# Cross-attention kernel: the non-transpose pieces of a step moved into one row behind its second pair of score matmuls

## The chip, the cores and the metric

One core of a Trainium2 chip runs the whole kernel. The metric is the device time of one execution in microseconds, the median of three runs. Beside it stands one execution taken by the hardware profiler, from which all rows below come.

## The reference

What has to be computed, cut to its core (4 batches, 512 queries, 504 text keys and 8 image keys, 20 heads of 16):

```python
q = _split_heads(hidden_states @ w_q, HEADS)
k = _split_heads(text @ w_k, HEADS)
v = _split_heads(text @ w_v, HEADS)
out_text = _merge_heads(_sdpa(q, k, v))
mask_ip = _ip_mask(bbox, B, S, hidden_states.dtype)
k_ip = _split_heads(ip_h @ w_k_ip, HEADS)
v_ip = _split_heads(ip_h @ w_v_ip, HEADS)
out_ip = _merge_heads(_sdpa(q, k_ip, v_ip, mask=mask_ip))
out = (out_text + IP_SCALE * out_ip) @ w_out + b_out + residual
```

## The kernel before

Each engine has its own instruction list, written out by hand, and semaphores between them. The work of a batch is 20 steps of 4 slots: step `s` is a group of four heads (`s // 4`) and a quarter of the keys (`s % 4`), and slot `j` is one head of the group. TensorE (PE) does in every step

- four score matmuls `st` (L681, into two banks `st_bank`, alternating), each turned into probabilities `P` by one exp on ScalarE (ACT, L858);
- four matmuls `mx` (L695, into two banks `mx_bank`, alternating), which compute scores the other way round for the group that comes six steps later (`LEAD`), and of which VectorE (DVE, L961) takes the maxima of the rows;
- `pv`, the four products of the probabilities of the step before with the values (L708, four narrow matmuls side by side);
- one to four "pieces" (`piece`), parts of the projections of the next batch, of the output of the last one, and of the image attention. The tables `FIRST` (batch 0), `MIDDLE` (batches 1 and 2) and `FINAL` (batch 3) say which pieces a step has.

`st` and `mx` stand in two quads of a step, slots 0 and 1 and slots 2 and 3: st, mx, st, mx. The `st` of a slot waits until the exp two slots earlier has read its bank, the `mx` of a slot until the maximum two slots earlier has been taken. So the first quad of a step waits for the exps and maxima of the second quad of the step before, and the second quad for those of the first. In batch 3 `st` has four banks instead of two, because the banks of the pieces are lent to it, and there `early` is 0 before the change already.

Some work of ACT and DVE stands between the exps and maxima. It is put there by the function `ends_of`: the drain of a piece's bank comes behind slot 3 of the step in which the piece ends, or behind slot 1 of the next step where it is the last piece of its step. Other work stands at fixed slots: on ACT the exp of the image scores behind slot 0 of step 12 (L885) and the copy of the output behind slot 1 of every fourth step (L868); on DVE a sum over the image scores behind slot 0 of step 13 (L1034), and copies of the values (`lay_values`, L973) behind slot 0 of step 1 of the later batches and behind slots of steps 17 to 19.

Piece kinds that the text names: `q` and `k` (L579, L584: 512 columns), `v` and `f` (L594, L639: 320 columns), `mt` (L599: the transposed maxima, one short transpose), `ipk` (L609) and `ipt` (L617, L618). The trace shows each full float32 matmul as two records, so one piece of `q`, `k`, `v` or `f` is "x2". "Lead" below is nothing of the code's `LEAD`.

Of the kernel before, what the change touches and what calls it, by code (L numbers as in the profile page):

```python
# [5 lines left out]
def cross_attention_kernel(  # L6
# [130 lines left out]
    def steps_of(b):  # L137
        return FIRST if b == 0 else FINAL if b == B - 1 else MIDDLE

    def pieces_of(steps):  # L140

        begun, found = {}, []
        for step in steps:
            found.append([])
            for kind, i, n in step:
                for _ in range(n):
                    c = begun.get((kind, i), 0)
                    begun[kind, i] = c + 1
                    found[-1].append(((kind, i), c))
        return found  # L150
# [14 lines left out]
    def batch_of(task, b):  # L165

        if task[0] == "kip":
            return 0
        if task[0] in ("q", "k", "qk", "v", "ipk", "ipt") or task == ("mt", 0):
            return b + 1  # L170
        return b - 1 if task[0] in ("pt", "oip", "f") else b
# [43 lines left out]
    with ctx:  # L215
# [344 lines left out]
        def _(pe):  # L560
# [102 lines left out]
            def st(b, s, j):  # L663

                g, kt = s // NT, s % NT
                h = g * GH + j
                i = UNITS * b + s * SLOTS + j
                if kt == 0 and j == 0:
                    pe.wait_ge(m_rows, 16 * (NG * b + g + 1))
                last = b == B - 1  # L670
                if last and s == 0 and j >= 2:
                    pe.wait_ge(work_free[j - 1], LENT[j - 1])
                elif last and s == WIDE and j >= 2:
                    pe.wait_ge(mx_read, UNITS * (b + 1))
                elif last and s > 0:
                    pe.wait_ge(exp_done, i - 3)
                elif i >= 2:
                    pe.wait_ge(exp_done, i - 1)
                bank = bank_of_st(b, s, j)
                at = j % 2 * HALF  # L680
                nc.tensor.matmul(bank[0:KT, :], kst[at:at + SR + 1, h // 2, kt * KT:(kt + 1) * KT].bitcast(f32r),  # L681
                                 qst[at:at + SR + 1, h // 2, :].bitcast(f32r),
                                 start=True, stop=True).then_inc(st_done, 1)

            def mx(b, u, j):

                g, n = u // NT, u % NT
                h = g * GH + (j ^ 1)
                i = UNITS * b + u * SLOTS + j
                if n == 0 and j == 0 and g % 2 == 0:  # L690
                    pe.wait_ge(stacked[g // 2], 16 * FILLS * (b + 1))
                if i >= 2:
                    pe.wait_ge(mx_read, i - 1)
                at = h % 2 * HALF
                nc.tensor.matmul(mx_bank[j % 2][:, 0:T], qst[at:at + SR, h // 2, n * QT:(n + 1) * QT].bitcast(f32r),  # L695
                                 kst[at:at + SR, h // 2, :].bitcast(f32r),
                                 start=True, stop=True).then_inc(mx_done, 1)
# [14 lines left out]
            def before(b, s):  # L712
                if s > 0:
                    pv(b, s - 1)
                elif b > 0:
                    pv(b - 1, STEPS - 1)

            def iteration(b):
                has_next = b < B - 1
                pieces = pieces_of(steps_of(b))  # L720
                for s in range(STEPS):
                    u = s + LEAD
                    for first in range(0, SLOTS, 2):
                        for j in (first, first + 1):
                            st(b, s, j)
                            if u < STEPS:
                                mx(b, u, j)
                            elif has_next:
                                mx(b + 1, u - STEPS, j)
                        if first == 0:  # L730
                            before(b, s)

                            early = 2 if pieces[s] and pieces[s][0][0][0] == "mt" else 1
                            if not has_next:
                                early = 0
                            for which, c in pieces[s][:early]:
                                piece(which, c, batch_of(which, b), b)
                    for which, c in pieces[s][early:]:
                        piece(which, c, batch_of(which, b), b)
# [20 lines left out]
            for b in range(B):  # L760
                iteration(b)
# [524 lines left out]
```

## Time and profile before

| | us |
|---|---|
| median of 3 runs | 421.24 |
| lowest, highest | 421.19, 425.94 |
| the profiled execution | 422.32 |
| its span, from first to last instruction | 420.5 |
| PE busy in the span | 406.0 |
| DVE busy | 270.1 |
| ACT busy | 219.7 |

The span is what the rows of the trace add up to; 1.8 us of the profiled execution lie around it. A timeline row gives the start in us from the span's start, the duration in us, the engine, the line, the operation, out<-in with the array rows and columns for a matmul, shapes, how many alike were merged, and in brackets how long the engine was idle before and what released it. The end of a PE record is modelled and overlaps the next start by about 0.07 us, so that lengths on PE are read from start to start.

### The profile page before, as it was taken

What the parts mean: (1) busy time and instruction counts of PE and PEld (TensorE: products, weight loads), DVE (VectorE), ACT (ScalarE), POOL (GpSimd) and SP (SyncE); (2) the same over time, 40 slices, a digit from 0 to 9 for tenths busy, and PEclk for the clock granted to TensorE, in tenths of its full rate; (3) what the DMA queues carried; (4) which work ended last, traced back from release to release, by engine and by line L of the source; (5) the groups of instructions that cost most, each with busy time, mean ns of one, the idle gap of its engine ahead of it and who ended that gap; (6) DMA issues with size and microseconds to landing.
All of it is one profiled execution on the core that took longest, in us unless ns stands there. A gap on an engine that the chain in (4) does not pass through costs nothing.

```text
span 420.5 us, 5472 instructions
## 1 busy us (share of the span) xinstructions
PE 406.0 (97%) x1868; PEld 158.1 (38%) x1868; DVE 270.1 (64%) x477; ACT 219.7 (52%) x434; POOL 84.0 (20%) x95
## 2 busy tenths in 40 slices
PE   7997999999999999999999999999999999999997
PEld 2442463333333433333344433333444433333324
DVE  6646656666675566667666657668665577877166
ACT  3110043766656556575655556565555576666740
POOL 9302000003221020403121010403210013424220
PEclk9996558999999999999999999999999999999999
DMA  7679970029438833359209553357119060012201
GB/s 222 231 155 251 240 208 0 3 79 189 129 82 178 198 90 89 115 125 207 54 25 160 135 153 84 109 133 154 45 30 157 26 174 21 15 41 60 88 6 63
DMA packets 33436, 47.57 MB, mean 113 GB/s; under 512 B 10560, under 2 KB 22080, under 8 KB 32640
## 3 DMA queue, kind: packets, MB, share of 16 engines
q1 hardware_dynamic: 28184, 42.92, 41.6%
q0 software_dynamic: 3168, 2.52, 2.3%
q10 hardware_dynamic: 2056, 1.77, 1.7%
q8 instruction: 15, 0.25, 0.3%
q14 instruction: 13, 0.11, 0.1%
HBM read 31.22 MB, written 13.30 MB: 106 GB/s over the span
## 4 chain that ended last, share of the span: by engine, by line
PE 87%; DMA 4%; DVE 3%; ACT 3%; issue 1%; SPq 0%; ACTq 0%; DVEq 0%
PE pv_bank L708 18%; PE st_bank L681 18%; PE work L594 10%; PE mx_bank L695 8%; PE work L584 7%; PE work L639 6%; PE work L579 5%; PE work L633 3%; ACT P L858 2%; PE work L589 2%; PE work L609 2%; DVE mrow L961 2%; DMA xT<-in_x_t_dram 2%; DMA kst<-parts_scratch 2%; PE work L681 1%
## 5 line engine op out<-in xcount | busy, mean ns | idle before, releaser
L961 DVE TENSOR_REDUCE mrow<-mx_bank 128x1 fp32r<-128x504 f32 x320 | 204.8, 674 | 112.6 <-PE mx_bank L695 112.2
L858 ACT ACTIVATE P<-st_bank 126x512 f32<-126x512 f32 x280 | 152.8, 596 | 121.4 <-PE st_bank L681 120.6
L695 PE MATMUL mx_bank<-kst,qst 48*128 48x504 f32 x320 | 125.1, 473 | 3.0 <-DVE mrow L961 2.6
L681 PE MATMUL st_bank<-qst,kst 49*126 49x512 f32 x280 | 104.2, 453 | 1.6 <-ACT P L858 1.6
L708 PE MATMUL pv_bank<-P,vaug 126*32 126x512 f32 x640 | 86.1, 610 | 0.7 <-ACT P L858 0.6
L681 PEld LDWEIGHTS st_bank<-qst,kst 49*126 49x126 f32 x280 | 42.6, 186 | 77.8 <-issue 45.8
L695 PEld LDWEIGHTS mx_bank<-kst,qst 48*128 48x128 f32 x320 | 52.0, 192 | 17.6 <-DVE mrow L961 15.8
L594 PE MATMUL work<-wv,cT 128*126 128x320 f32 x128 | 48.5, 493 | 0.0
L1138 POOL DMA_DIRECT2D den_scratch<-denc x18 | 10.4, 580 | 170.3 <-DVE denc L980 170.3
L584 PE MATMUL work<-cT,wkd 128*128 128x512 f32 x64 | 33.7, 623 | 0.0
L594 PEld LDWEIGHTS work<-wv,cT 128*126 128x126 f32 x128 | 22.2, 199 | 20.9 <-issue 16.7
L639 PE MATMUL work<-wo,oT 128*128 128x320 f32 x72 | 25.8, 467 | 2.0 <-ACT mT L794 1.9
L579 PE MATMUL work<-xT,wqd 128*128 128x512 f32 x48 | 25.8, 633 | 1.5 <-DMA xT<-in_x_t_dram 1.5
L708 PEld LDWEIGHTS pv_bank<-P,vaug 126*32 126x32 f32 x640 | 12.7, 108 | 26.1 <-issue 23.9
L1142 POOL DMA_DIRECT2D den<-den_scratch x18 | 11.6, 643 | 51.1 <-DMA den_scratch<-denc 51.1
L794 ACT ACTIVATE vst<-work 126x320 f32<-126x320 f32 x16 | 7.0, 440 | 28.0 <-PE work L594 25.6
L926 DVE TENSOR_TENSOR parts<-work,parts 128x512 fp32r<-128x512 f32 x20 | 13.8, 691 | 10.8 <-ACT parts L807 10.8
L858 ACT ACTIVATE P<-work 126x512 f32<-126x512 f32 x30 | 16.3, 595 | 7.8 <-PE work L681 7.8
L1151 POOL TENSOR_TENSOR num<-num,den 128x512 f32<-128x512 f32 (+1 forms) x10 | 12.8, 1276 | 34.6 <-DMA den<-den_scratch 34.6
L807 ACT ACTIVATE parts<-work 128x512 fp32r<-128x512 f32 x20 | 12.0, 602 | 13.8 <-PE work L579 5.0
L639 PEld LDWEIGHTS work<-wo,oT 128*128 128x128 f32 x72 | 11.7, 188 | 15.1 <-issue 10.2
L591 PE MATMUL work<-cT,wkd 128*64 128x512 f32 x32 | 15.7, 606 | 0.0
(99 smaller groups left out, 308.7 us busy)
## 6 DMA issues: line engine op xcount, KB each, us to landing
parts_scratch<-parts SPq DMA_DIRECT2D x15, 512.0 KB, 2.9
cT<-in_ctx_t_dram SPq DMA_DIRECT2D x4, 1024.0 KB, 7.7
qst<-parts_scratch SPq DMA_DIRECT2D x16, 256.0 KB, 5.4
kst<-parts_scratch SPq DMA_DIRECT2D x15, 252.0 KB, 7.8
qst<-parts_scratch SPq DMA_DIRECT2D x24, 128.0 KB, 5.0
kst<-parts_scratch SPq DMA_DIRECT2D x23, 126.0 KB, 7.1
xres<-in_x_dram SPq DMA_DIRECT2D x4, 640.0 KB, 5.2
out_dram<-ob SPq DMA_DIRECT2D x16, 160.0 KB, 1.8
```

What stands on the lines that cost most here:

```text
L579: last = nc.tensor.matmul(bank[:, :], wqd[:, c, 128 * i:128 * (i + 1)], xT[:, c, :], start=(c == 0), stop=ends)
L584: last = nc.tensor.matmul(bank[:, :], wkd[:, c, 128 * i:128 * (i + 1)], cT[:, c, :], start=(c == 0), stop=ends)
L591: last = nc.tensor.matmul(bank[64:128, :], wkd[:, c, 128 * i:D], cT[:, c, :], start=(c == 0), stop=ends)
L594: last = nc.tensor.matmul(bank[0:KT, 0:D], cT[:, c, i * KT:(i + 1) * KT], wv[:, c, :], start=(c == 0), stop=ends)
L639: last = nc.tensor.matmul(bank[:, 0:D], oT[:, c, i * QT:(i + 1) * QT], wo[:, c, :], start=(c == 0), stop=ends)
L681: nc.tensor.matmul(bank[0:KT, :], kst[at:at + SR + 1, h // 2, kt * KT:(kt + 1) * KT].bitcast(f32r), qst[at:at + SR + 1, h // 2, :].bitcast ...
L695: nc.tensor.matmul(mx_bank[j % 2][:, 0:T], qst[at:at + SR, h // 2, n * QT:(n + 1) * QT].bitcast(f32r), kst[at:at + SR, h // 2, :].bitcast( ...
L708: last = nc.tensor.matmul(pv_bank[32 * j:32 * (j + 1), :], vaug[:, kt, g * GH + j, :], P[:, s % 2, j, :], start=(kt == 0), stop=(kt == NT ...
L858: nc.scalar.activation(P[:, s % 2, j, :], bank[0:KT, :], ACT.Exp, scale=SCALE).then_inc(exp_done, 1)
L926: nc.vector.tensor_tensor(parts[:, p, 1, :].bitcast(f32r), bank[:, :], parts[:, p, 0, :], ALU.subtract).then_inc(free, 1)
L961: nc.vector.tensor_reduce(mrow[:, group % 2, at:at + 1].bitcast(f32r), mx_bank[j % 2][:, 0:T], axis=AX.X, op=ALU.max).then_inc(mx_read, 1)
L1151: nc.gpsimd.tensor_tensor(out=num[0:rows, t], in0=num[0:rows, t], in1=den[0:rows, t], op=ALU.mult).then_inc(normed, 1)
```

## The change

In each step of batches 0 to 2, `pv` was followed by one piece, or by two where the first is `mt`. Now only an `mt` stands there; every other piece stands behind the second quad, in the order it had. No instruction is added or removed, and ACT, DVE, GpSimd (POOL) and SyncE (SP) keep their order.

```diff
                         if first == 0:
                             before(b, s)
 
-                            early = 2 if pieces[s] and pieces[s][0][0][0] == "mt" else 1
-                            if not has_next:
-                                early = 0
+                            early = 1 if has_next and pieces[s] and pieces[s][0][0][0] == "mt" else 0
                             for which, c in pieces[s][:early]:
                                 piece(which, c, batch_of(which, b), b)
                     for which, c in pieces[s][early:]:
```

PE in step 12 of batch 1, whose pieces are three of `f` 0 and one of `f` 1. Before:

```order
L681 MATMUL st_bank0<-qst,kst 126x512
L695 MATMUL mx_bank0<-kst,qst 128x504
L681 MATMUL st_bank1<-qst,kst 126x512
L695 MATMUL mx_bank1<-kst,qst 128x504
L708 MATMUL pv_bank<-P,vaug 32x512 x4
L639 MATMUL work2<-wo,oT 128x320
L681 MATMUL st_bank0<-qst,kst 126x512
L695 MATMUL mx_bank0<-kst,qst 128x504
L681 MATMUL st_bank1<-qst,kst 126x512
L695 MATMUL mx_bank1<-kst,qst 128x504
L639 MATMUL work2<-wo,oT 128x320 x2
L639 MATMUL work1<-wo,oT 128x320
```

The same place now:

```order
L681 MATMUL st_bank0<-qst,kst 126x512
L695 MATMUL mx_bank0<-kst,qst 128x504
L681 MATMUL st_bank1<-qst,kst 126x512
L695 MATMUL mx_bank1<-kst,qst 128x504
L708 MATMUL pv_bank<-P,vaug 32x512 x4
L681 MATMUL st_bank0<-qst,kst 126x512
L695 MATMUL mx_bank0<-kst,qst 128x504
L681 MATMUL st_bank1<-qst,kst 126x512
L695 MATMUL mx_bank1<-kst,qst 128x504
L639 MATMUL work2<-wo,oT 128x320 x3
L639 MATMUL work1<-wo,oT 128x320
```

The `f` piece (L639) between `pv` and the second quad has joined the three behind it, and only `pv` separates the two quads.

PE from `pv` of step 18 of batch 1 to the first `mx` of step 19; step 18 has the pieces `mt` and `ipk` 1. Before:

```order
L708 MATMUL pv_bank<-P,vaug 32x512 x4
L599 MATMUL work2<-idf,mrow 16x128
L609 MATMUL work0<-parts,kipb 32x512 x3
L681 MATMUL st_bank0<-qst,kst 126x512
L695 MATMUL mx_bank0<-kst,qst 128x504
L681 MATMUL st_bank1<-qst,kst 126x512
L695 MATMUL mx_bank1<-kst,qst 128x504
L681 MATMUL st_bank0<-qst,kst 126x512
L695 MATMUL mx_bank0<-kst,qst 128x504
```

The same place now:

```order
L708 MATMUL pv_bank<-P,vaug 32x512 x4
L599 MATMUL work2<-idf,mrow 16x128
L681 MATMUL st_bank0<-qst,kst 126x512
L695 MATMUL mx_bank0<-kst,qst 128x504
L681 MATMUL st_bank1<-qst,kst 126x512
L695 MATMUL mx_bank1<-kst,qst 128x504
L609 MATMUL work0<-parts,kipb 32x512 x3
L681 MATMUL st_bank0<-qst,kst 126x512
L695 MATMUL mx_bank0<-kst,qst 128x504
```

The `ipk` piece (L609) has moved between the second quad of step 18 and the first quad of step 19, which followed each other directly; `mt` has stayed.

## Rows read from the trace of the kernel before

**Rows 1.** The page: busy us, share of the span and instructions by engine.

```profile
PE 406.0 (97%) x1868; PEld 158.1 (38%) x1868; DVE 270.1 (64%) x477; ACT 219.7 (52%) x434; POOL 84.0 (20%) x95
```

**Rows 2.** Waits of PE: engine line, waited for, us in total, times, longest.

```profile
PE mx_bank L695 <- DVE mrow L961: 2.6, 4, 0.8
...
PE st_bank L681 <- ACT P L858: 1.6, 4, 0.5
```

**Rows 3.** Timeline of step 5 of batch 1, a plain step.

```profile
171.44 0.49 PE L681 MATMUL st_bank<-qst,kst 49*126 49x512 f32 x1
...
171.97 1.09 ACT L858 ACTIVATE P<-st_bank 126x512 f32<-126x512 f32 x2 [0.63 <-PE st_bank L681]
172.00 1.27 DVE L961 TENSOR_REDUCE mrow<-mx_bank 128x1 fp32r<-128x504 f32 x2 [0.44 <-PE mx_bank L695]
172.09 1.06 PE L708 MATMUL pv_bank<-P,vaug 126*32 126x512 f32 x8
...
173.09 1.12 PE L584 MATMUL work<-cT,wkd 128*128 128x512 f32 x2
...
174.15 0.49 PE L681 MATMUL st_bank<-qst,kst 49*126 49x512 f32 x1
...
175.87 0.50 PE L681 MATMUL st_bank<-qst,kst 49*126 49x512 f32 x1
```

**Rows 4.** Timeline of step 12 of batch 1: its pieces, ACT's work, step 13's start.

```profile
204.12 0.73 ACT L885 ACTIVATE ipp<-ipp 128x640 f32<-128x640 f32 x1
204.75 0.59 ACT L858 ACTIVATE P<-st_bank 126x512 f32<-126x512 f32 x1
204.75 0.81 PE L639 MATMUL work<-wo,oT 128*128 128x320 f32 x2
...
205.49 0.50 PE L681 MATMUL st_bank<-qst,kst 49*126 49x512 f32 x1
...
206.16 1.88 PE L639 MATMUL work<-wo,oT 128*128 128x320 f32 x6
...
207.97 0.50 PE L681 MATMUL st_bank<-qst,kst 49*126 49x512 f32 x1
```

**Rows 5.** Chain that ended last: start us, us, what; four k pieces in the prologue.

```profile
12.83 3.52 PE work L584 x8
```

**Rows 6.** Timeline of step 11 of batch 3, with nothing between pv and second quad.

```profile
376.00 1.27 DVE L961 TENSOR_REDUCE mrow<-mx_bank 128x1 fp32r<-128x504 f32 x2 [0.56 <-PE mx_bank L695]
376.09 1.06 PE L708 MATMUL pv_bank<-P,vaug 126*32 126x512 f32 x8
377.09 0.49 PE L681 MATMUL work<-qst,kst 49*126 49x512 f32 x1
...
377.42 0.39 PE L695 MATMUL mx_bank<-kst,qst 48*128 48x504 f32 x1
```

**Rows 7.** Timeline of step 13 of batch 1, DVE.

```profile
209.14 0.81 DVE L1034 TENSOR_REDUCE ipden<-ipp 128x80 f32<-128x640 f32 x1
```

**Rows 8.** Timeline of step 17 of batch 1: value copy and the last mx.

```profile
228.55 0.42 DVE L973 COPY vaug<-vst 126x256 f32<-126x256 f32 x1 [0.93 <-ACT vst L794]
...
229.61 0.49 PE L695 MATMUL mx_bank<-kst,qst 48*128 48x504 f32 x1
```

**Rows 9.** Timeline of steps 0 and 19 of batch 1: quads that lose time.

```profile
149.11 0.39 PE L681 MATMUL st_bank<-qst,kst 49*126 49x512 f32 x1
...
149.44 0.49 PE L695 MATMUL mx_bank<-kst,qst 48*128 48x504 f32 x1
...
236.37 0.50 PE L681 MATMUL st_bank<-qst,kst 49*126 49x512 f32 x1 [0.46 <-ACT P L858]
...
237.70 1.06 PE L708 MATMUL pv_bank<-P,vaug 126*32 126x512 f32 x8
```

**Rows 10.** The page's 40 slices: granted clock in tenths; then pv of batch 0's step 1.

```profile
PEclk9996558999999999999999999999999999999999
...
61.92 1.93 PE L708 MATMUL pv_bank<-P,vaug 126*32 126x512 f32 x8
```

## Prediction

> **What bounds the kernel now.** I first read busy time by engine: PE is busy for 406.0 of the 420.5 us, DVE for 64% and ACT for 52% [rows 1]. So the end is set by how long PE's list takes, and by the moments at which it stands still. Then I read PE's waits: for DVE and ACT in the quads they come to 2.6 and 1.6 us in eight places [rows 2]. A wait that the view lists is only one in which PE had nothing else running; half a quad can be late without being listed, and such places have to be found in the timeline. Third, the timeline of a plain step gives the pattern that repeats [rows 3]: quad one at 171.44, `pv` at 172.09, one piece at 173.09, quad two at 174.15, one piece, next step at 175.87. In lengths: quad 0.65, `pv` 1.00, `k` piece 1.06, quad and second piece 1.72; 4.43 us in all. DVE and ACT finish their two maxima and two exps in the shadow of what PE does between two quads.
>
> **What changes on PE: joined pieces.** PE's work is the same, but it costs less when pieces follow each other. In step 12 of batch 1 the one `f` behind `pv` took 205.49 - 204.75 = 0.74 us, and the run of three behind quad two took 207.97 - 206.16 = 1.81 [rows 4]. Each further piece of a run is therefore (1.81 - 0.74) / 2 = 0.535, and a run costs 0.20 once, for getting into it and out of it. For 512 columns: a lone `k` is 1.06 [rows 3], and four in a row in the prologue took 3.52, 0.88 each [rows 5], so a run costs 0.18. Where two runs become one, 0.19 us is saved.
>
> How often: in steps 2, 6, 10, 14 and 18 the `mt` stays, so there are still two runs and nothing is saved. Of the other fifteen steps of a batch all fifteen of `MIDDLE` (batches 1 and 2) and ten of `FIRST` (batch 0) have full pieces on both sides: 40 x 0.19 = 7.6 us. Step 1 of batch 0, at the lower clock, adds about 0.3. Together **-7.9**.
>
> The Trainium skill, TensorEngine Tiling (Array Packing), Key Properties, says that changing the tiling mode, not just the tile, drains TensorE. A plain step goes from quads (two row halves) to `pv` (four column strips), full array, quads, full array, quads: five changes, and four after the edit. The rule names no price. Read strictly it also speaks against the full saving, since `pv` to quad remains a change of mode; at half the price the 7.6 us would be 3.8 us and the time by this 419.5. The trace shows the pair: in batch 3 `pv` with a quad behind it takes 377.09 - 376.09 = 1.00 [rows 6], the same as with a piece behind it [rows 3], so I keep 0.19.
>
> **What changes in the waits: the gap behind quad one.** Before, `pv` and a piece lay between quad one and quad two (2.05 us); now only `pv` (1.00). In exchange all pieces lie behind quad two. In a plain step the two maxima end at 172.00 + 1.27 = 173.27, 1.83 behind the quad's start [rows 3]. The second `mx` of the new quad two would start at 0.65 + 1.00 + 0.33 = 1.98. That leaves 0.15 us; between quad two and the next quad one it was 1.72 + 0.33 - 1.83 = 0.22. In batch 3 just this pattern runs: maxima end at 376.00 + 1.27 = 377.27, the `mx` starts at 377.42, 0.33 behind its quad's start, with nothing lost [rows 6]. The exps end at 171.97 + 1.09 = 173.06, 1.62 behind the start, against a second `st` at 1.98: 0.36 to spare. So plain steps don't wait. What stands on DVE or ACT between quad one's two maxima or exps no longer fits:
>
> - Step 13: the sum over the image scores (0.81 us from 209.14 [rows 7]) comes before the maximum of slot 1, which then ends at about 209.95 + 0.63 = 210.58. The new `mx` wants 207.97 + 1.98 = 209.95. PE loses 0.65; three batches: +2.0.
> - Step 12: ACT's exp of the image scores (0.73 from 204.12) pushes the exp of slot 1 to 204.75 + 0.59 = 205.34 [rows 4]. Quad one began 1.65 before 204.75, at 203.10, so its `st` wants 205.08. With the hand-over 0.3; three batches: +0.9.
> - Step 17 of batches 1 and 2: a copy of the values waits for ACT until 228.55, and the last `mx` follows at 229.61 [rows 8], whatever PE did before. The `f` piece of 0.74 that filled this time now stands behind it: 2 x 0.74 = +1.5.
> - Step 1 of batches 1 and 2: another value copy behind slot 0; 0.42 us at most [rows 8] less 0.15 to spare: 0.2 each, +0.4.
>
> Together **+4.8**. Each could lie between nothing (PE has a record running) and twice that (the delay passes on to the next quad); I take the single value, since the next quad now comes behind all pieces, over 2.5 us after quad two.
>
> **Waits that go.** Where a step had all its pieces in front, quad two and the next quad one followed each other directly: steps 2 to 3 of batch 0, 18 to 19 of batches 1 and 2. There PE stood for 0.46, and the quad from 236.37 to 237.70 took 1.33 instead of 0.65 [rows 9]: 1.1 lost. Now the `ipk` piece lies between. Its run pays some 0.2 to 0.3 of its own, and as it is shorter than 1 us about 0.4 of the wait stays; -0.45 in each of three places, -1.4. Elsewhere a maximum pushed late made the second `mx` late, as in step 0 of batch 1, where it started 0.33 behind its `st` [rows 9]; there are about three places like that, behind quad two, where the gap is now longer: -1.0. Together **-2.4**, with bounds 0 (the wait moves to the other quad) and the 4.2 us of all eight listed waits.
>
> What else moves: pieces that stood in front end about 1 us later, and with them ACT's and DVE's drains and the stores and loads that SP issues for them. In a plain step the drain behind slot 3 finds the first piece ended when the exps of quad two end (1.62 behind its start, against 0.65 + 1.06 for the piece), so the cover is thin but there, and the next quad one comes 0.9 us later still. `mt` is not moved, so the transposed maxima arrive no later.
>
> **Sum.** -7.9 + 4.8 - 2.4 = -5.5 us. The span of 420.5 becomes 415.0; the median of the runs, 421.24, lies 1.1 below the profiled execution's 422.32, and I subtract from the median: **415.7 us**, 1.3% less. Its own range is 413.5 to 418. The largest saving, with none of the new waits, is 10.3 (410.9); with the new waits doubled and no old one gone it is a loss of 1.7 (422.9).
>
> **Rivals.**
> 1. The new waits are mostly hidden, and the saving stands alone: 421.24 - 10.3 = 410.9. For it: batch 3 takes this gap without loss [rows 6]. Against: the sum in step 13 is five times the spare 0.15 us.
> 2. ACT becomes the bound in quad two. Rows 6 show the maxima alone, since `st` has four banks there; in batches 0 to 2 it has two. If a drain of 0.6 us before the exp of slot 0 is late in twelve steps a batch by 0.3 beyond the 0.36 to spare, that is +10.8 less nothing else: 426.5, slower. It decides from 0.15 us per such step, where the saving is gone (36 x 0.15 = 5.4).
> 3. The 0.19 us is not a run's cost, but paid by the quads wherever they come: the joins save nothing, and +4.8 - 2.4 leaves 423.6. Against it are the equal 1.00 of rows 3 and 6.
> 4. The clock. In slices 4 to 7 of 40 (10.5 us each) the granted clock was 0.6, 0.5, 0.5 and 0.8, that is some 30 us at 1.2 GHz, behind a stretch in which PE stood for maxima between short matmuls; elsewhere it is 2.4 GHz [rows 10]. If the new waits brought one such stretch more: `pv` took 1.93 there against 1.06 [rows 10, 3], so 30 x (1 - 1.06/1.93) = 13.5 is lost and the time is 429.2. Against: batch 3 waits more than the other batches and keeps the clock. The Trainium skill, TensorE: Matmul & The Clock Gate, A second HAM failure mode, says that cycling through PSUM banks with many short idle times can make the clock fall and rise again; no row of batches 1 to 3 shows it.
>
> **How the numbers follow.** My forecast has 0.66, rival 1 0.16, rival 2 0.08, rival 3 0.06, rival 4 0.04. About 2% (8.4 us, to 412.8) is what a measurement of this kernel can tell from no change. Faster by more than that are most of rival 1 and a little of the forecast: 0.16. Slower by more (429.7) is a part of rivals 2 and 4: 0.03. The range of 412.3 to 419.5 takes in the forecast's own, half of rival 1 and the small outcomes of rival 2.
>
> **What would show it.** In the changed profile a plain step is 4.25 us, `k` pairs show as x4 within 1.95; step 13 has an `mx` some 0.65 us behind its `st`, step 12 an `st` 0.3 late, step 17 a last `mx` over 1 us late; waits of PE for DVE in the quads grow, for ACT stay below 2 us. A plain step that stays at 4.43 makes the first term wrong; quads of over 0.7 us in plain steps make the 0.15 us wrong; a slice below 9 behind the eighth means the clock.

## The result, and the profile after

| | before | after |
|---|---|---|
| median of 15 runs, us | 421.61 | 418.48 |
| lowest, highest | 418.33, 425.94 | 417.18, 420.45 |
| the profiled execution | 422.32 | 419.72 |
| its span | 420.5 | 417.9 |

The ratio is 0.9937, with a 95% interval of 0.9913 to 0.996: a gain of 0.6%, where 1.3% was forecast (415.7 us); the medians differ by 3.1 us, where 5.5 was forecast. One run of before, the 425.94, is in the slower state and is left out of the ratio. The time went in the direction of the forecast and lies in the range given; rivals 1 to 3, which end at 410.9, 426.5 and 423.6, do not describe it. The 419.5 that the prediction worked out for joins at half price is nearer, but the plain step below shows the full price.

The page of the changed kernel: busy us, share of the span and instructions by engine, and the granted clock in 40 slices.

```profile
PE 403.0 (96%) x1868; PEld 164.7 (39%) x1868; DVE 271.1 (65%) x477; ACT 220.2 (53%) x434; POOL 84.0 (20%) x95
...
PEclk9996768999999969999999999999999999999999
```

The same 1868 instructions keep PE busy for 3.0 us less than in [rows 1]. The clock row differs from [rows 10] in two places: slices 5 and 6 read 7 and 6 instead of 5 and 5, and there is a 6 in slice 15, where before had only nines. That is the sign which the prediction named for the clock.

PE's waits in the quads (engine line, waited for, us in total, times, longest):

```profile
PE mx_bank L695 <- DVE mrow L959: 5.6, 10, 0.9
```

The waits for DVE rose from 2.6 to 5.6 us, and those of `st` for ACT, 1.6 us in [rows 2], are gone from the list of this profile (e4 below, the same kernel, has 0.3). That is the direction the prediction gave for both.

A plain step, step 5 of batch 1, which answers to [rows 3]:

```profile
170.88 0.50 PE L681 MATMUL st_bank<-qst,kst 49*126 49x512 f32 x1
...
171.45 1.27 DVE L959 TENSOR_REDUCE mrow<-mx_bank 128x1 fp32r<-128x504 f32 x2 [1.31 <-PE mx_bank L695]
171.53 1.06 PE L708 MATMUL pv_bank<-P,vaug 126*32 126x512 f32 x8
172.53 0.49 PE L681 MATMUL st_bank<-qst,kst 49*126 49x512 f32 x1
...
173.19 1.98 PE L584 MATMUL work<-cT,wkd 128*128 128x512 f32 x4
...
175.11 0.50 PE L681 MATMUL st_bank<-qst,kst 49*126 49x512 f32 x1
```

From start to start it takes 175.11 - 170.88 = 4.23 instead of 4.43 us. Both quads still take 0.65 and 0.66, so none of them waits with only `pv` between; the two `k` pieces take 175.11 - 173.19 = 1.92 instead of twice 1.06 [rows 3]. The size of one join and the 0.15 us to spare are as forecast.

Steps 12 and 13 of batch 1, beside [rows 4] and [rows 7]:

```profile
202.79 0.73 ACT L883 ACTIVATE ipp<-ipp 128x640 f32<-128x640 f32 x1
203.41 0.59 ACT L856 ACTIVATE P<-st_bank 126x512 f32<-126x512 f32 x1
203.42 0.49 PE L681 MATMUL st_bank<-qst,kst 49*126 49x512 f32 x1
...
204.06 0.49 PE L681 MATMUL st_bank<-qst,kst 49*126 49x512 f32 x1
...
208.00 0.81 DVE L1032 TENSOR_REDUCE ipden<-ipp 128x80 f32<-128x640 f32 x1
208.48 0.49 PE L681 MATMUL st_bank<-qst,kst 49*126 49x512 f32 x1
...
209.45 0.49 PE L695 MATMUL mx_bank<-kst,qst 48*128 48x504 f32 x1 [0.23 <-DVE mrow L959]
```

In step 12 the exp of the image scores pushes the exp of slot 1 to 203.41, and the second `st` of quad two starts 0.64 behind the first instead of 0.33: 0.3 us, as said. In step 13 the last `mx` starts 0.97 behind the quad's start instead of 0.33: 0.64 us, where 0.65 was said. Only 0.23 of it stands in brackets, because another record was running for the rest; this is why the list of waits cannot be summed to a price.

Step 17 of batch 1, beside [rows 8]:

```profile
227.03 0.50 PE L681 MATMUL st_bank<-qst,kst 49*126 49x512 f32 x1
...
227.54 0.29 DVE L971 COPY vaug<-vst 126x256 f32<-126x256 f32 x1 [0.92 <-ACT vst L792]
...
228.48 0.50 PE L695 MATMUL mx_bank<-kst,qst 48*128 48x504 f32 x1 [0.72 <-DVE mrow L959]
```

The last `mx` comes 1.45 behind its quad's start, "over 1 us late" as forecast, behind a value copy that itself waits for ACT.

So most of the steps came as worked out. What did not is seen when the span is divided. The profiles of four more executions of after and two more of before (experiments e4, e5, e9 to e12 below) are in the table; the borders are the starts of the first score matmul of a step in the timeline.

| profile | up to step 0 | steps 0, 1 of batch 0 | step 2 to the end | of it step 0 of batch 1 |
|---|---|---|---|---|
| before | 53.33 | 14.50 | 352.69 | 4.85 |
| before, e5 | 53.22 | 14.57 | 352.52 | 4.86 |
| before, e12 | 53.00 | 14.02 | 352.61 | 4.85 |
| after | 51.89 | 15.01 | 351.02 | 7.38 |
| after, e4 | 52.89 | 15.29 | 347.80 | 4.23 |
| after, e9 | 52.62 | 15.82 | 348.78 | 4.23 |
| after, e10 | 53.81 | 15.85 | 347.73 | 4.23 |
| after, e11 | 53.22 | 15.21 | 347.78 | 4.23 |

Three things are read from it. From step 2 on, after is 4.8 us shorter in three of its five profiles (352.6 against 347.8); the forecast had -5.2 for this part. A fourth, e9, lost one us more in a single step, of which more below. Steps 0 and 1 of batch 0 became longer, where -0.3 was forecast. And one profile in five, the one that came with the result, loses 3.1 us in step 0 of batch 1.

### The profile page after: what moved, and what is told of

It reads as the page before. It is cut to its first block, busy times and chain, and to the rows that moved or that the text cites. A ratio compares the mean times of both kernels' runs of the same rounds, so it can differ in the third digit from the quotient of the medians.

```text
span 417.9 us, 5472 instructions
## 1 busy us (share of the span) xinstructions
PE 403.0 (96%) x1868; PEld 164.7 (39%) x1868; DVE 271.1 (65%) x477; ACT 220.2 (53%) x434; POOL 84.0 (20%) x95
## 4 chain that ended last, share of the span: by engine, by line
PE 84%; DVE 5%; DMA 4%; ACT 4%; issue 1%; SPq 0%; ACTq 0%; DVEq 0%
PE pv_bank L708 17%; PE st_bank L681 16%; PE mx_bank L695 9%; PE work L594 9%; PE work L584 6%; PE work L639 5%; PE work L579 5%; DVE mrow L959 3%; PE work L633 3%; ACT P L856 2%; PE work L589 2%; PE work L609 2%; DMA xT<-in_x_t_dram 2%; DMA kst<-parts_scratch 2%; PE work L681 1%
## 5 line engine op out<-in xcount | busy, mean ns | idle before, releaser
L708 PE MATMUL pv_bank<-P,vaug 126*32 126x512 f32 x640 | 87.0, 616 | 0.7 <-ACT P L856 0.6
L695 PEld LDWEIGHTS mx_bank<-kst,qst 48*128 48x128 f32 x320 | 53.0, 191 | 22.0 <-DVE mrow L959 19.9
L594 PE MATMUL work<-wv,cT 128*126 128x320 f32 x128 | 44.0, 473 | 0.0
L584 PE MATMUL work<-cT,wkd 128*128 128x512 f32 x64 | 31.5, 612 | 0.0
L639 PE MATMUL work<-wo,oT 128*128 128x320 f32 x72 | 23.6, 455 | 2.0 <-ACT mT L792 1.9
L584 PEld LDWEIGHTS work<-cT,wkd 128*128 128x128 f32 x64 | 11.1, 189 | 13.3 <-issue 13.3
L639 PEld LDWEIGHTS work<-wo,oT 128*128 128x128 f32 x72 | 12.4, 189 | 9.4 <-issue 3.3
```

What stands on the lines that cost most here:

```text
L584: last = nc.tensor.matmul(bank[:, :], wkd[:, c, 128 * i:128 * (i + 1)], cT[:, c, :], start=(c == 0), stop=ends)
L594: last = nc.tensor.matmul(bank[0:KT, 0:D], cT[:, c, i * KT:(i + 1) * KT], wv[:, c, :], start=(c == 0), stop=ends)
L639: last = nc.tensor.matmul(bank[:, 0:D], oT[:, c, i * QT:(i + 1) * QT], wo[:, c, :], start=(c == 0), stop=ends)
L708: last = nc.tensor.matmul(pv_bank[32 * j:32 * (j + 1), :], vaug[:, kt, g * GH + j, :], P[:, s % 2, j, :], start=(kt == 0), stop=(kt == NT ...
```

## The experiments

The first question was that loss of 3.1 us. The timeline of after shows `pv` at 146.77 taking twice its time, and the windows (stretch, its length, busy us of PE, PEld, DVE, ACT and POOL with instructions, then granted clock, DMA share and GB/s) show why:

```profile
146.77 1.94 PE L708 MATMUL pv_bank<-P,vaug 126*32 126x512 f32 x8
```

```profile
144.00:146.00 2.00, 2.00 (x11) 1.15 (x9) 1.84 (x6) 1.52 (x3) 0.56 (x1) 1.00 1.03 378
146.00:148.00 2.00, 2.00 (x14) 0.56 (x13) 1.27 (x2) 1.51 (x3) 0.10 (x1) 0.70 0.20 68
148.00:150.00 2.00, 2.00 (x9) 0.72 (x6) 0.50 (x1) 1.13 (x3) 0.54 (x1) 0.50 0.12 29
...
154.00:156.00 2.00, 2.00 (x16) 0.64 (x12) 1.71 (x4) 1.36 (x3) 0.00 (x0) 1.00 0.64 200
```

The granted clock falls to 1.2 GHz from about 146.8 to 153.6 us while PE has a record running all the time. Just before it, in step 19 of batch 0, the eight transposes of the two `ipt` pieces now stand in one row instead of four in front of quad two and four behind. Theory A: that row brings the fall. Theory B: the fall has nothing to do with it.

**e1, the row split again.** After, with one edit:

```diff
                             early = 1 if has_next and pieces[s] and pieces[s][0][0][0] == "mt" else 0
+                            if b == 0 and s == STEPS - 1:
+                                early = 1
```

> The changed kernel, with one ipt piece put back between the quads in step 19 of batch 0, so that its eight transposes no longer stand in one row. Theory A (the row of eight transposes is followed by a stretch at 1.2 GHz, from 146.8 to 153.6 us in the profile of the changed kernel, and that stretch takes 2.9 us of the saving): no such stretch behind step 19 of batch 0, step 0 of batch 1 back from 7.38 to about 4.25 us, the time about 415.5 us, 1.4% under the kernel before. Theory B (such stretches fall by chance, or come from elsewhere): the time stays within 1 us of the changed kernel's 418.5.

Measured: 420.98 us, ratio to before 0.9981 (0.9948 to 1.0013). The fall is there, with the row split (same columns, e1):

```profile
146.00:148.00 2.00, 2.00 (x11) 1.04 (x14) 1.91 (x7) 2.00 (x6) 0.56 (x1) 0.71 0.16 53
148.00:150.00 2.00, 2.00 (x10) 0.34 (x8) 0.62 (x1) 0.34 (x2) 0.64 (x1) 0.50 0.01 2
```

**e2, only the row.** Before, with the `ipt` pieces of step 19 of batch 0 alone behind quad two:

```diff
-                            if not has_next:
+                            if not has_next or (b == 0 and s == STEPS - 1):
```

> The kernel before, with only step 19 of batch 0 changed: both ipt pieces behind the second quad. Theory A: a stretch at 1.2 GHz behind that step and 2.5 to 3 us over the kernel before (less about 0.3 for the wait that goes). Theory B: within 0.5 us of the kernel before.

Measured: 420.61 us, 0.9976 (0.9941 to 1.0012), and no fall of the clock at 146.8. From step 2 on its profile has 351.98, 0.6 less than before; of that 0.42 is step 0 of batch 1 (4.43 instead of 4.85).

**e4, after once more.** No edit.

> The changed kernel again, unaltered, beside the other three: 418 to 419 us. Theory A expects the stretch at 1.2 GHz behind step 19 of batch 0 in this profile too; theory B expects it elsewhere or not at all.

Measured: 418.75 us, 0.9932 (0.9893 to 0.9971), and this profile of the same kernel has no fall (same columns, e4):

```profile
146.00:148.00 2.00, 2.00 (x12) 1.11 (x11) 1.18 (x5) 1.35 (x4) 0.56 (x1) 1.00 0.89 318
148.00:150.00 2.00, 2.00 (x15) 0.86 (x14) 1.61 (x3) 1.82 (x4) 0.62 (x1) 1.00 0.00 0
```

Theory A, that this row alone makes the fall, does not stand against e1, e2 and e4 together: the fall comes without the row, and the row comes without the fall. Where e4 has 1.00 the step takes 4.23, so the fall is worth 7.38 - 4.23 = 3.15 us.

**e3, the two slots.** The prediction's largest new waits are in steps 12 and 13 (+2.9). After, with ACT's exp and DVE's sum behind slot 1 instead of slot 0:

```diff
-                        if (s, j) == (12, 0):
+                        if (s, j) == (12, 1):
...
-                        if (s, j) == (13, 0):
+                        if (s, j) == (13, 1):
```

> The changed kernel, with ACT's exp of the image scores moved from behind slot 0 to behind slot 1 of step 12, and DVE's sum over them from slot 0 to slot 1 of step 13. If these two stand in the new gap as the prediction says (0.65 and 0.3 us in each of three batches), steps 12 and 13 come out 0.3 and 0.6 to 0.7 us shorter and the time 2.5 to 3 us under the changed kernel. The rival: the delay only passes on to slot 2 and the gain is under 1 us.

Measured: 414.68 us, 0.9829 (0.9781 to 0.9878). Step 12 of batches 1 and 2 goes from 5.08 to 4.67 and step 13 from 5.39 to 4.66. From step 2 on the profile has 344.02 instead of 347.8: -3.8, of which 0.31 is step 13 of batch 3, which the change had not touched (there nothing lay between the quads before either). That is more than the 2.5 to 3 us expected, because steps 12 and 13 give back 0.41 and 0.73 each. The waits named are real, and they end when their cause is moved.

**e7, the same slots in before.** The edit of e3 on the kernel before.

> The kernel before, with only the two image-score moves (exp behind slot 1 of step 12, sum behind slot 1 of step 13). If these waits are made by the change, the moves are worth nothing here: steps 12 and 13 within 0.1 us of the kernel before, the time within 1 us. If they cost PE time in any order, 2 to 3 us less.

Measured: 420.83 us, 0.9978 (0.9946 to 1.0011). Steps 12 and 13 stay within 0.04 us of before; from step 2 on there is 352.17 instead of 352.6, and 0.31 of that is again step 13 of batch 3. So the slots cost nothing until the change took the piece between the quads away. They are waits of the change.

**e5, before once more.** No edit; the counterpart of e4.

> The kernel before, unaltered, against itself: ratio 1 within its interval, which shows what these comparisons can tell. Where its stretches at 1.2 GHz lie, and how long they are in all, is the question: if they are a matter of chance, its steps have the same lengths as in the first profile outside those stretches, while the span differs by 1 to 2 us. If they belong to the order of the pieces, they lie where they lay, at 35.6 to 66.3 us.

Measured: 421.79 us, 0.999 (0.996 to 1.0019). Its profile repeats that of before: 352.52 from step 2 on, and no late fall.

**e8, the start.** In step 0 of batch 0 the long piece L652 (24 short matmuls) stood between the two quads; there is no `pv` yet. After the change nothing lies between them. After, with that piece put back:

```diff
+                            if b == 0 and s == 0:
+                                early = 1
```

> The changed kernel, with the kip piece of step 0 of batch 0 back between the quads, and nothing else. There the two quads follow each other without even pv between them, at the lower clock: steps 0 and 1 together should come from 15.0 to 15.3 back to 14.2, the time 0.8 to 1 us under the changed kernel. The rival: the wait only moves to the next quad, and the two steps keep their sum.

Measured: 417.83 us, 0.9908 (0.9872 to 0.9943). PE's timeline of step 0, first of e4 (after as it is), then of e8:

```profile
52.89 0.79 PE L681 MATMUL st_bank<-qst,kst 49*126 49x512 f32 x1
...
54.36 0.79 PE L681 MATMUL st_bank<-qst,kst 49*126 49x512 f32 x1 [0.26 <-ACT P L856]
...
55.41 0.78 PE L695 MATMUL mx_bank<-kst,qst 48*128 48x504 f32 x1 [0.26 <-DVE mrow L959]
...
56.72 4.62 PE L652 MATMUL work<-cipT,ob 128*128 128x32 f32 x24
```

```profile
53.88 0.79 PE L681 MATMUL st_bank<-qst,kst 49*126 49x512 f32 x1
...
55.03 4.61 PE L652 MATMUL work<-cipT,ob 128*128 128x32 f32 x24
...
61.05 0.79 PE L681 MATMUL st_bank<-qst,kst 49*126 49x512 f32 x1 [0.26 <-ACT P L858]
```

In e4 the second quad takes 56.72 - 54.36 = 2.36 us, because it waits for exps and maxima that have only just begun; with the piece in between it is the next quad one that follows directly, at 61.05. By the profiles e8 gets back about 0.5 us: its steps 0 and 1 take 15.65 us, with a stretch at 1.2 GHz that ends 15.2 us behind the start of step 0; those of e3, which has the order of after there, take 16.12 with one that ends 15.3 behind. Step 0 gets back 1.21 us and step 1 loses 0.72 of it, so the rival, that the wait moves on, holds for the larger part.

**e6, all together.** After, with the edits of e3 and e8, and the value copies moved one slot on, away from between the two maxima of a quad:

```diff
-            LAY = [{(19, j): j for j in range(NG - 1)}, {(17, 0): 0, (17, 2): 1, (18, 2): 2, (19, 0): 3}]
+            LAY = [{(19, j): j for j in range(NG - 1)}, {(17, 1): 0, (17, 2): 1, (18, 2): 2, (19, 1): 3}]
...
-                        if (s, j) == (1, 0) and has_last:
+                        if (s, j) == (1, 1) and has_last:
```

> The changed kernel, with the work that stands in the new gap moved behind slot 1 (ACT's exp and DVE's sum of the image scores in steps 12 and 13, value copies in steps 1, 17 and 19), and the kip piece of step 0 of batch 0 back between the quads. If the new gap is what took the saving: steps 12 and 13 as in the run with the image scores moved (-0.4 and -0.7 each), step 17 of batches 1 and 2 from 6.75 to about 5.6, step 1 of batches 1 and 2 from 4.43 to 4.25, steps 0 and 1 of batch 0 together 0.8 shorter; in all some 7 us under the changed kernel, about 411 us. The rival, that a delayed maximum is only passed on: steps 17 and 1 stay as they are, and the time is that of the run with the image scores moved, 414.7.

Measured: 410.32 us, 0.9755 (0.9707 to 0.9803), the best of all. Its profile has 341.15 from step 2 on, 6.65 less than after. In its profile step 13 and step 17 of batch 1 read:

```profile
201.01 0.50 PE L681 MATMUL st_bank<-qst,kst 49*126 49x512 f32 x1
...
201.12 0.81 DVE L1034 TENSOR_REDUCE ipden<-ipp 128x80 f32<-128x640 f32 x1
...
201.35 0.39 PE L695 MATMUL mx_bank<-kst,qst 48*128 48x504 f32 x1
...
218.82 0.50 PE L681 MATMUL st_bank<-qst,kst 49*126 49x512 f32 x1
...
219.34 0.29 DVE L973 COPY vaug<-vst 126x256 f32<-126x256 f32 x1 [0.34 <-ACT vst L794]
...
219.49 0.81 PE L639 MATMUL work<-wo,oT 128*128 128x320 f32 x2
```

The second `mx` of step 13 starts 0.34 behind its quad again, with the sum now behind both maxima. In step 17 PE is at the `f` piece 0.67 behind the quad's start; in after the last `mx` alone began at 1.45. That step falls from 6.75 to 5.53, and step 1 of batches 1 and 2 from 4.43 to 4.24. PE's waits in the quads for DVE are 2.4 us:

```profile
PE mx_bank L695 <- DVE mrow L961: 2.4, 4, 0.8
```

**e9, e10, e11 (after) and e12 (before).** One profile each, to see how often the late fall comes and where the early one lies.

> The changed kernel, one more profile, to see where its stretches at 1.2 GHz lie. If the late stretch of 6.8 us at 146.8 us belongs to the changed order together with where the clock's changes happen to fall, it shows again in about half of the profiles of the changed kernel (it did in two of four with the kip piece late, one of them with an ipt piece put back), with 3 us each time, and not in the kernel before. If it is chance that any kernel meets, it shows in few of them, and as well in the kernel before.

> The changed kernel, another profile: as the one before it. Outside stretches at 1.2 GHz every step has the length that it has in the other profiles of this kernel, within 0.03 us; from step 2 of batch 0 to the end 347.8 us, or 351 with a late stretch.

> The changed kernel, a third profile: from step 2 of batch 0 to the end 347.8 us, or 351 with a late stretch.

> The kernel before, another profile: no stretch at 1.2 GHz behind 70 us if the late stretch belongs to the changed order; from step 2 of batch 0 to the end 352.5 to 352.7 us.

Measured: 419.02, 419.18 and 418.01 us for after, 421.43 for before; before beside them took 423.49. The spans are 417.2, 417.4, 416.2 and 419.6. None has the late fall, so it is in one of five profiles of after and in none of three of before, which does not settle whether it belongs to the order. The early stretch at 1.2 GHz lasts 30.7, 34.1 and 30.7 us in e9 to e11, and 27.3 in e12.

From step 2 of batch 0 to the end of batch 2 the steps of a kernel repeat from profile to profile within 0.05 us, with few exceptions. One is step 1 of batch 1 in e9: 5.53 us instead of 4.43, at the full clock. In e9 it reads:

```profile
152.93 1.28 POOL L1149 TENSOR_TENSOR num<-num,den 128x512 f32<-128x512 f32 x1 [3.01 <-DMA den<-den_scratch]
152.97 1.39 DVE L971 COPY vaug<-vst 126x256 f32<-126x256 f32 x1
...
155.00 0.49 PE L695 MATMUL mx_bank<-kst,qst 48*128 48x504 f32 x1 [0.82 <-DVE mrow L959]
```

The value copy behind slot 0 takes 1.39 us instead of 0.28 and ends 0.15 behind POOL's product `num`. In the 14 profiles of this text 16 value copies begin while that product runs: 14 of them end 0.15 us behind it and take 0.32 to 1.39 us, and the other two, of 0.28, began in its last 0.04 us. In the new gap such a copy holds up the second maximum, and with it PE. In step 1 of batch 3 it happened in all five profiles of after: the step takes 4.11 to 4.54 us instead of 4.00, most of which the next step gives back.

How much of the measured difference is the clock can be seen from the spans of all runs whose mean granted clock is recorded, 66 of before and 30 of after:

| mean clock of the run | before, median span | after, median span | difference |
|---|---|---|---|
| all | 420.4 (66) | 416.85 (30) | -3.55 |
| 0.963 | 420.4 (25) | 416.3 (13) | -4.1 |
| 0.967 | 419.4 (13) | 415.5 (5) | -3.9 |
| 0.971 or more | 416.9 (9) | none | |

At an equal mean clock after is about 4.0 us shorter. This is rough: at 0.963 the spans of before lie within 0.7 us, but those of after from 415.8 to 419.4, and the profiles of after and e4 have the same 0.963 and 417.9 and 416.0 us, since it matters where the stretches lie. Before had a clock of 0.971 or more in 9 of its 66 runs, after in none of 30; without these nine the mean of the spans differs by -3.84 us instead of -3.35. (The -3.1 of the first table is from 15 runs of each.)

## Why the prediction was right or wrong

The sum was -5.5 us, and the order of the instructions gives -4.3. Two steps of the prediction failed there: the count of the joins that save anything, and step 0 of batch 0, which it left out. A third thing, the clock, which the sum took as unchanged, stands between -4.3 and the medians. Term by term, from the lengths of the steps and of the rows of pieces in the profiles (start to start):

| term | forecast | measured |
|---|---|---|
| joined pieces, from step 2 of batch 0 on | -7.6 | -6.7 |
| new waits: step 13 | +2.0 | +2.2 |
| step 12 | +0.9 | +1.2 |
| step 17 | +1.5 | +1.5 |
| step 1 of batches 1 and 2 | +0.4 | +0.4 |
| waits that go | -2.4 | -3.4 |
| steps 0 and 1 of batch 0 | -0.3 | +0.5 |
| sum | -5.5 | -4.3 |

From step 2 on the forecast of -5.2 came close to the -4.8 in part by luck: the joins saved 0.9 us less and the new waits cost 0.5 more than was said, and the waits that go gave 1.0 more.

**Joined pieces: the size of one was right, the number was not.** In 33 of the 40 places counted the pieces of a step together took 0.19 to 0.20 us less, as in step 5 above. One, step 12 of batch 0, saved 0.15. Six saved nothing: steps 7 and 8 of the two middle batches, and steps 11 and 13 of batch 0. PE in step 7 of batch 1, before and after:

```profile
181.98 0.66 PE L624 MATMUL work<-idf,ipp 128*128 128x128 f32 x4
182.56 0.50 PE L681 MATMUL st_bank<-qst,kst 49*126 49x512 f32 x1
...
183.22 0.64 PE L589 MATMUL work<-xT,wqd 128*64 128x512 f32 x1
...
185.09 0.49 PE L681 MATMUL st_bank<-qst,kst 49*126 49x512 f32 x1
```

```profile
181.86 0.66 PE L624 MATMUL work<-idf,ipp 128*128 128x128 f32 x4
182.45 0.64 PE L589 MATMUL work<-xT,wqd 128*64 128x512 f32 x1
...
184.32 0.50 PE L681 MATMUL st_bank<-qst,kst 49*126 49x512 f32 x1
```

The piece L624 has the tile 128\*128, L589 (with L591) behind it 128\*64. With L589 behind it L624 takes 182.45 - 181.86 = 0.59, with the quad behind it 182.56 - 181.98 = 0.58; the `qk` row takes 1.87 in both kernels (185.09 - 183.22, 184.32 - 182.45). The step is 4.77 us before and after. The step of the prediction that failed is its count: "all fifteen of `MIDDLE` (batches 1 and 2) and ten of `FIRST` (batch 0) have full pieces on both sides: 40 x 0.19". It counted pieces; but in all six places a piece with a tile 64 columns wide (`qk`) stands beside one of another width (128, 126 or 32), and that border costs as much as one to a quad. In step 5 there are five borders before (quad, `pv`, piece, quad, piece, quad) and four after, and 0.20 us is saved; in step 7 there are five before and five after, since the one from 128\*128 to 128\*64 takes the place of the one removed, and nothing is saved.

Not every difference of the recorded shape is such a border. `v` (128\*126) joined to `f` (128\*128) in step 13 of batch 1 saved the full 0.20. And in step 6 of batch 1 in before, `mt` (128\*16) stands in front of a `k`:

```profile
177.53 0.28 PE L599 MATMUL work<-idf,mrow 128*16 128x128 f32 x1
177.64 1.02 PE L584 MATMUL work<-cT,wkd 128*128 128x512 f32 x2
178.59 0.49 PE L681 MATMUL st_bank<-qst,kst 49*126 49x512 f32 x1
```

The two take 178.59 - 177.53 = 1.06 us. Apart they take 0.21 (the `mt` in after, where a quad follows it) and 1.06, so that `mt` and `k` were joined already, at the 0.20 of a join and across 128\*16 to 128\*128. So in the steps with `mt` the joining saves nothing, as the prediction said. Why 64 columns count and 16 do not is open.

The Trainium skill, TensorEngine Tiling (Array Packing), Key Properties, says that changing the tiling mode drains TensorE. Steps 5 and 7 agree with it. The prediction weighed the rule for the plain step, where its full price held, and did not apply it to the pieces among themselves.

**New waits: right.** +5.3 for +4.8, each in its place. e3 took those of steps 12 and 13 away again at their price, and e7 shows that they belong to the change; e6 did the same for step 1, and in step 17 it gave 1.22 us for the 0.73 that the change had cost, so part of that wait was there before. The +0.4 of step 1 rests on a copy of 0.42 us "at most": e9 had one of 1.39, and one us more.

**Waits that go: more went than forecast.** Steps 18 and 19 of batches 1 and 2 lost 0.62 between them in each batch beyond the join, and steps 2 and 3 of batch 0 0.73, where 0.45 was said for each place. In steps 18 and 19 the time in which PE stood still is gone, but quad one of step 19 still takes 1.26 us (1.33 before). Smaller waits elsewhere came to 1.4 where 1.0 was said (the largest, in step 0 of batch 1, 0.42).

**The first two steps: wrong in sign.** The prediction gave step 1 of batch 0 a join of 0.3 and did not look at step 0, whose quads have no `pv` between them. There the change makes the direct succession that it removes elsewhere, at the lower clock. Step 0 takes 8.37 us instead of 7.16 in every profile of after, and step 1 gives part of it back. At an equal time left at 1.2 GHz the two steps cost about 0.5 more than before: 15.01 against 14.50, where the stretch ends 13.0 and 12.9 us behind the start of step 0. The pair of e3 and e8 above gives the same half. In the other profiles of after the stretch ends up to 14.7 behind, and the two steps take up to 15.85.

**The clock.** From -4.3 by the order to -3.1 in the medians 1.2 us are left. Part of it may be the choice of the 15 runs, since over all runs the spans differ by -3.55; the rest is put down to how long and where PE ran at 1.2 GHz, a part of rival 4 in small, which is argued and not shown. The late fall of 6.8 us took 3.1 us from the profile that came with the result, but was in one of five profiles of after, so it does not explain the median by itself. The early stretch ended at 66.4 to 68.5 us in four profiles of after (64.9 in the fifth), and at 64.8 to 66.3 in those of before. It begins before any instruction that the change moves, but it ends 12 to 15 us behind the start of step 0, where the orders differ already, so the order may lengthen it. That no run of after had a clock above 0.967 is hardly chance: with e2 and e7, which start in the order of before, 15 of 90 runs had 0.971 or more, and with e1 and e3, which start in that of after, none of 48. Why, stays open, as does why the late fall comes: after and e1 have it, and they are also the two profiles in that order whose early stretch is short (23.9 us in two parts), while the other five have 30.7 to 34.1 us in one and no late fall. The prediction's rival 4 tied a fall to new waits of PE; here PE has a record running in all of the 26.8 us before it.

Rival 2 needed a late exp in most steps of a batch; plain steps of 4.23 us with quads of 0.65 rule it out, and rival 3 with it. The saving without new waits, rival 1, is what e6 comes near to after two slots, two value copies and one piece were moved: 410.32 against the 410.9 named there, though e6 also takes waits away that before had.

## What to carry to other kernels

When work between two dependent groups is gathered in one place, the saving is counted by the borders between array tiles that go, not by pieces, and the cost by what else the draining engines do inside the shortened gap. Look for that work first: here new waits behind four such slots took 5.3 us of the 10.1 that joins and old waits brought, and moving that work by one slot gave 6.65 us from step 2 on, more than the 4.8 of the change itself. Where a kernel's clock differs from run to run, compare stage by stage, and spans at an equal granted clock, before a small difference is given a cause.

## What the runs showed of the hardware

- At 2.4 GHz one border less between array tiles is worth about 0.2 us: a plain step went from 4.43 to 4.23. A border between 128\*128 and 128\*64 costs as much as one to a quad, since joining pieces of these two widths left step 7 at 4.77; one between 128\*16 and 128\*128 cost nothing (step 6).
- A copy on DVE that begins while POOL multiplies `num` ends 0.15 us behind that instruction: 0.28 us became up to 1.39, in 14 copies of 16.
- The granted clock can fall to 1.2 GHz with a matmul running all the time: 6.8 us from 146.8 on, which cost 3.1 us, in one of five profiles of the same kernel.
- The early stretch at 1.2 GHz lasted 20.5 to 34.1 us in the profiles of these kernels (in four of them in two parts), and 27.3 to 30.7 in three of the same kernel before. The Trainium skill, TensorE: Matmul & The Clock Gate, What's actually happening, says that how many matmuls run cold at a kernel's start differs from run to run of one kernel. The runs here agree for a stretch that begins 34 to 38 us behind the start, with mean clocks of 0.952 to 0.975 for before and spans of 424.5 to 416.6 beside them.
